# One gate projection and a small modulation product moved within the rounds of an attention and expert-routing kernel

### Which function is being tuned?

```python
x = hidden_states                                   # [4, 1024, 256], float32
sa, ca, ga, sb, cb, gb = split(silu(c) @ wmod)      # six modulation rows for each batch
ga, gb = bounded away from zero at 0.25, sign kept
h = layernorm(x) * (1 + ca) + sa
q, k, v, gate = h @ Wq.T, h @ Wk.T, h @ Wv.T, h @ Wg.T      # 8 heads of 32
q, k = rope(q), rope(k)
kv, ksum, vsum = einsum('bshd,bshe->bhde', k, v), k.sum(1), v.sum(1)
o = (q @ kv * scale + vsum) / (q . ksum * scale + 1024) + depthwise_conv5(v)
x = x + ga * ((o * gate) @ Wo.T)
h = layernorm(x) * (1 + cb) + sb                    # second norm
w = softmax(h @ router.T); top 6 of 32 by (w + bias), renormalised
x = x + gb * (sum over chosen experts of w_e * ffn_e(h) + shared_ffn(h))
```

### Which lines change?

In rounds 1 to 3 the logits run in two blocks of 16 products around `turn_v(1)`, with no gate projection among them. The first half of the gate projection comes behind the key-value product, ahead of the turning of the rows, and still goes to `ps_wide[:, 1]`. ScalarE copies the first half of the values between its two first taps of the convolution, not after both, and copies the gate after the exponentials. The wait for the gate's copy stands ahead of the second numerators only. In round 0 the second half of the values is turned into `ps_wide[:, 1]` at once, without a wait for the first half's copy, ahead of the gate projection; the second modulation columns come behind the key-value product, and VectorE takes them after the mask.

```diff
@@ ScalarE
-                def copy_v(hf):
+                def copy_v(hf, banks):
                     act.wait_ge(s_kvt, b * HALVES + hf + 1)
                     nc.scalar.copy(v_sb[:, hf * TPH:(hf + 1) * TPH, :, 0:P],
-                                   ps_kv[:].rearrange("p a (t c n) -> p (a t) c n", c=C, n=P)).then_inc(s_kvc, 1)
+                                   banks.rearrange("p a (t c n) -> p (a t) c n", c=C, n=P)).then_inc(s_kvc, 1)
...
-                    first_tap()
-                    copy_v(0)
+                    first_tap(0)
+                    first_tap(1)
+                    copy_v(0, ps_kv[:])
+                    copy_v(1, ps_wide[:, 1])
                     copy_g(0, ps_wide[:, 0])
-                    copy_v(1)
                     copy_vrow()
...
                 if front and back:
                     copy_vt(1, ps_wide[:, 0])
-                    first_tap()
-                    copy_v(0)
-                    copy_v(1)
-                    copy_g(0, ps_wide[:, 1])
+                    first_tap(0)
+                    copy_v(0, ps_kv[:])
+                    first_tap(1)
+                    copy_v(1, ps_kv[:])
                     copy_vrow()
                 if back:
                     exponentials()
+                if front and back:
+                    copy_g(0, ps_wide[:, 1])
+                if back:
                     copy_rows(0)
@@ TensorE
+                def logits(first_pair, end):
+
+                    pe.wait_ge(s_h2t, a * PAIRS + PAIRS)
+                    for t in range(2 * first_pair, 2 * end):
+                        for d in range(C):
+                            last = mm(ps_narrow[:, 0, t * E:(t + 1) * E], h2t[:, d, t * P:(t + 1) * P], wr[:, d, :],
+                                      start=(d == 0), stop=(d == C - 1))
+                    if end == PAIRS:
+                        last.then_inc(s_lg, 1)
...
                         pe.wait_ge(s_vt, 1)
-                        turn_v(0)
+                        turn_v(0, ps_kv)
                         pe.wait_ge(s_vt, 2)
+                        pe.wait_ge(s_qkread, 4)
+                        turn_v(1, ps_wide[:, 1])
                         project(wg, h1t, 0, ps_wide[:, 0], s_gp)
-                        pe.wait_ge(s_kvc, 1)
-                        turn_v(1)
-                        second_columns()
...
                         pe.wait_ge(s_vt, b * HALVES + 1)
-                        turn_v(0)
-                        pe.wait_ge(s_qkread, b * 4 + 4)
-                        among_logits(wg, h1t, 0, 1, s_gp)
+                        turn_v(0, ps_kv)
+                        logits(0, 2)
+                        pe.wait_ge(s_kvc, b * HALVES + 1)
+                        turn_v(1, ps_kv)
+                        logits(2, PAIRS)
...
                     last.then_inc(s_kv, 1)
+                    if first:
+                        second_columns()
                     if back:
+                        project(wg, h1t, 0, ps_wide[:, 1], s_gp)
                         turn_rows(0)
                         turn_rows(1)
 
                     pe.wait_ge(s_kvm, b + 1)
+                    numerators(0)
                     pe.wait_ge(s_g, b * HALVES + 1)
-                    numerators(0)
                     numerators(1)
@@ VectorE
                     convolve_by_chunk(range(1, 3))
+                    mask_kv()
                     second_columns()
-                    mask_kv()
```

More of the change, by code:

```diff
@@ L713, in body, with first_tap @@
                 a = b - 1
-                def first_tap():
+                def first_tap(c):
                     act.wait_ge(s_vt, b * HALVES + HALVES)
[L718 to L721, removed]
+                    nc.scalar.activation(lepe[:, c], vt[:, c, 0:S], ACT.Identity, bias=lb[:, c:c + 1],
+                                         scale=lw[:, c, 0:1]).then_inc(s_tap, 1)
                 def copy_h2(p):
@@ L983, in turn, with turn_v @@
                     last.then_inc(done, 1)
-                def turn_v(hf):
+                def turn_v(hf, banks):
                     for i in range(TPH):
@@ L990, in turn_v @@
                             at_col = (i % 2) * D + c * P
-                            last = nc.tensor.transpose(ps_kv[:, i // 2, at_col:at_col + P], vt[:, c, cols], ident)
+                            last = nc.tensor.transpose(banks[:, i // 2, at_col:at_col + P], vt[:, c, cols], ident)
                     last.then_inc(s_kvt, 1)
@@ L1039, in among_logits @@
                         pe.wait_ge(s_h2t, a * PAIRS + PAIRS)
-                        if front and i == 2:
-                            pe.wait_ge(s_kvc, b * HALVES + 1)
-                            turn_v(1)
                         for t in (2 * i, 2 * i + 1):
```

### What did one profiled run look like?

How to read it: one execution, slowest core, us unless ns; L and a number is a source line. 1 busy time by engine, 2 the same in 40 slices (tenths; PEclk the granted TensorE clock), 3 DMA queues, 4 the chain that set the end, 5 groups by cost and what they waited for, 6 DMA issues and landing times.

```text
span 752.3 us, 13386 instructions
## 1 busy us (share of the span) xinstructions
PE 714.2 (95%) x4366; PEld 585.2 (78%) x4366; DVE 475.5 (63%) x1212; ACT 393.0 (52%) x930; POOL 410.6 (55%) x420
## 2 busy tenths in 40 slices
PE   4998999999998999989999999999999999999993
PEld 3666678577677566569999999998999999998451
DVE  3887889789899627335555444444444454446998
ACT  6575756865671553136665665554656565653000
POOL 0000000677777777777777777777666566666100
PEclk9999999999999999999999999999999999999997
DMA  9510010243343999377777788657765676679995
GB/s 323 179 64 0 1 57 1 105 179 117 129 179 125 387 411 366 124 232 224 250 259 250 258 253 285 221 181 228 227 203 174 190 214 198 189 252 388 400 411 184
DMA packets 82748, 158.30 MB, mean 210 GB/s; under 512 B 14446, under 2 KB 55667, under 8 KB 82424
## 3 DMA queue, kind: packets, MB, share of 16 engines
q1 hardware_dynamic: 58472, 96.60, 39.0%
q0 software_dynamic: 19968, 56.67, 20.2%
q10 hardware_dynamic: 4240, 4.19, 1.6%
HBM read 88.02 MB, written 73.57 MB: 215 GB/s over the span
## 4 chain that ended last, share of the span: by engine, by line
PE 56%; POOL 23%; DVE 9%; issue 8%; DMA 2%; ACT 1%; SPq 0%; DVEq 0%; POOLq 0%
POOL expert_rows L563 20%; PE ps_wide L1269 16%; PE ps_wide L1284 12%; PE ps_kv L1269 8%; PE ps_narrow L1257 6%; PE ps_wide L1029 3%; POOL expert_outs L594 3%; PE ps_wide L1022 2%; PE ps_kv L1365 1%; DVE arena L1859 1%; PE ps_narrow L1365 1%; DVE arena L1598 1%; PE ps_kv L1197 1%; DMA arena<-expert_rows 1%; PE ps_wide L905 1%
## 5 line engine op out<-in xcount | busy, mean ns | idle before, releaser
L563 POOL DMA_INDIRECT expert_rows<-arena,slot_i x192 | 192.8, 1004 | 191.6 <-DVE arena L1584 133.3
L594 POOL DMA_INDIRECT expert_outs<-arena,meta x224 | 217.7, 972 | 95.8 <-DVE arena L1808 50.2
L834 ACT COPY arena<-arena 128x512 f32 x224 | 127.4, 615 | 139.8 <-PE ps_narrow L1257 134.3
L1808 DVE TENSOR_SCALAR arena<-ps_wide,meta 128x256 f32<-128x256 f32 x224 | 98.1, 480 | 120.4 <-PE ps_wide L1284 119.8
L1269 PEld LDWEIGHTS ps_wide<-arena 128*128 128x128 f32 x1200 | 145.4, 192 | 4.1 <-ACT arena L817 0.2
L1269 PE MATMUL ps_wide<-arena 128*128 128x128 f32 x1200 | 146.4, 275 | 0.0
L1284 PE MATMUL ps_wide<-arena 128*128 x448 | 115.3, 380 | 1.3 <-issue 0.7
L1284 PEld LDWEIGHTS ps_wide<-arena 128*128 128x128 f32 x448 | 76.5, 190 | 7.7 <-issue 1.9
L1269 PEld LDWEIGHTS ps_kv<-arena 128*128 128x128 f32 x592 | 71.8, 192 | 1.9
L1269 PE MATMUL ps_kv<-arena 128*128 128x128 f32 x592 | 72.2, 275 | 0.0
L817 ACT COPY arena<-ps_narrow 128x512 f32<-128x512 f32 x112 | 64.7, 578 | 11.2 <-PE ps_narrow L1257 11.2
(11 more groups left out here) (244 smaller groups left out, 1049.4 us busy)
## 6 DMA issues: line engine op xcount, KB each, us to landing
arena<-expert_rows SPq DMA_DIRECT2D x224, 160.0 KB, 3.1
arena<-expert_outs SPq DMA_DIRECT2D x48, 512.0 KB, 12.3
arena<-w_experts SPq DMA_DIRECT2D x32, 384.0 KB
expert_rows<-pad_row SPq DMA_DIRECT2D x33, 160.0 KB, 5.2
expert_outs<-arena,meta POOLq DMA_INDIRECT x224, 3.2
out<-x ACTq DMA_DIRECT2D x7, 512.0 KB, 10.8
x<-x SPq DMA_DIRECT2D x3, 1024.0 KB, 11.0
h_cols<-arena SPq DMA_DIRECT2D x6, 512.0 KB, 3.6
```

What stands on the lines that cost most here:

```text
L563: nc.gpsimd.indirect_dma_start(rows, bass.IndirectOffsetOnAxis(ap=slots_i[b % 2][:, t, k:k + 1], axis=0), hrows[b % 2][:, t, :], None, bou ...
L594: nc.gpsimd.indirect_dma_start(outs, bass.IndirectOffsetOnAxis(ap=meta_i[:, j % METAS, 1:2], axis=0), yb[j % OUTS], None, bounds_check=las ...
L834: last = nc.scalar.copy(wgu[:, j % 4:j % 4 + 1, :], wall[:, bass.ds(expert[j], 1), 0:DOWN])
L1808: v.tensor_scalar(yb[j % OUTS], ps_wide[:, 1, p % 2, j % DUO * D:(j % DUO + 1) * D], meta[:, j % METAS, 0:1], None, ALU.mult).then_inc(s_y ...
```

### How long did it take before?

| what | value |
|---|---|
| median of 3 runs | 755.63 us (755.05 to 756.16) |
| profiled execution | 754.34 us, span 752.3 us |
| TensorE busy | 714.2 us, 95% of the span |
| VectorE, ScalarE, GpSimd busy | 475.5, 393.0, 410.6 us |
| granted TensorE clock, mean | 0.994 |
| chain that ended last | TensorE 56%, GpSimd 23% (of it 20% the row writes of line 563), VectorE 9% |
| half a gate projection in one piece, round 1 | 120.81 to 124.24 us, where TensorE's next work starts |
| gate projection among the logits, round 1 | from 97.28 to 105.08 us, `turn_v(1)` of 0.87 us within |
| eight of the 32 products of the logits | 0.81 us from start to the next start |
| `choose`, round 1 | 110.52 to 114.80 us on VectorE |
| one indirect row write, to the start of the next | 1.28 us |

### What did the forecast say?

TensorE's work and GpSimd's row writes were taken to meet at the expert blocks, which TensorE bounds to the end. The sum was 755.6 - 1.0 - 1.0 = 753.6 us, range 751.8 to 755.5 us.

### Did it help?

The edit cost 0.74% of the run time.

The kernel after takes 760.27 us (median of 13 runs, 754.89 to 766.06) against 755.30 us (13 runs, 754.15 to 756.29): 0.7% slower, ratio 1.0074, 95% interval 1.0047 to 1.0100. The spread is part of the result: 11.2 us between its runs, 2.1 us between those of before. Its profiled execution took 761.34 us with a span of 759.4 us.

A forecast was written before the change was run, and what follows sets the result against it.

The forecast's parts named there:

- The failed step: TensorE, rounds 1 to 3: a new wait of about 1.2 us before `turn_v(1)`, for ScalarE's copy ending near 100.0 us.
- two waits of 0.41 us: TensorE, round 1: the 0.41 us wait for the mask and another 0.41 us ahead of the ranks would go.
- come out about even: TensorE, rounds 1 to 3: two 0.41 us waits and about 0.25 us saved, against a new wait of about 1.2 us.
- both chains: TensorE's work and GpSimd's row writes, meeting where the expert blocks start; round 0 was to gain 1.0 us on both.
- GpSimd's first row write: Round 1: VectorE's waits go, about 1.0 us is left at the slots, and GpSimd starts 2.0 us earlier.
- the whole gain of 2.0 us: Expert blocks: their start moves by what both chains gain, 1.0 and 1.0 us, and TensorE-bound blocks carry it to the end.
- a rival at 757.5 us: Rounds 1 to 3: wait before `turn_v(1)` nearer 2 us, gate copy holds second numerators, TensorE loses 2 us; slower had 0.09.

### Why was the prediction wrong?

It forecast 753.6 us; the kernel takes 760.27 us against 755.30 us.

**The main cause.** The change makes TensorE wait 0.95 us ahead of the turning of the values' second half, between two blocks of narrow logit products, in each of rounds 1 to 3. Behind that wait the granted clock falls to half, 1.2 GHz, and the rest of the logits and the key-value product run slow: the product takes 5.73, 6.10 and 6.06 us where it took 3.77 us before. With one spare 128x512 product of 0.86 us put into that wait, the order of all other work unchanged, the key-value product is back at 3.77 us in all three rounds and the time is 756.77 us, 3.5 us less. With a wait of 2.76 us ahead of the output projection of round 0 filled as well, by three such products, it is 754.32 us, another 2.5 us less. These 6.0 us are the whole loss of 5.0 us and a little more.

**Where the loss is made.** With only round 0 changed the kernel took 755.31 us, ratio 0.9999 (0.9989 to 1.0008) to before. With only rounds 1 to 3 changed it took 758.84 us, ratio 1.0043 (1.0025 to 1.0060). The two together, 3.7 us, do not make up the 5.0 us of the whole change, whose runs spread over 11 us; what the rest is stays open.

**The failed step.** The prediction saw the wait. It named its cause (the copy of the values' first half, which the turning needs, ends too late), gave it 1.2 us (0.95 us measured), and set it against two waits of 0.41 us, for the mask and for the ranks, that would go and 0.25 us saved by running the gate projection in one piece, so that TensorE's rounds 1 to 3 "come out about even". The waits of 0.41 us did go. What failed is the price: the wait was counted as the time in it, and the clock behind it was put at nothing, with all work at the durations of the rows of before, which were taken at full clock. Behind the wait 3.4, 5.0 and 3.4 us were lost to the clock in the profiled execution.

The Trainium skill, "TensorE: Matmul & The Clock Gate", Part 1, tells of a clock that passes half or all of its pulses, 1.2 or 2.4 GHz, by how busy TensorE has lately been. The trace agrees: behind the wait of round 1 the granted clock is 1.00 up to about 102.5 us, 0.50 to about 109.4 us and 1.00 again, and the values between are means over a change.

**Round 0.** The prediction counted 1.0 us gained here on both chains. The wait for the mask ahead of the numerators, 1.25 us before, is gone, and they start at 52.78 us for 53.97 us. The output projection, which VectorE releases, starts 0.7 us earlier, or 1.1 us when counted from the first turning of values, which this execution began 0.35 us later. Up to there the forecast held. But it let the wait ahead of that projection move along unchanged. TensorE gained more than VectorE, the wait grew from 2.27 to 2.76 us, and the clock fell at its end, near 65.0 us: the projection took 5.15 us instead of 3.69 us. The same fall, 5.27 us, came with round 0 changed alone, and that kernel gained nothing. With the wait filled by three products the projection took 3.69 us.

**GpSimd's first row write.** 2.0 us earlier was forecast; it came 3.0 us later (136.77 us for 133.78 us). The clock had cost 1.5 us in round 0, and in round 1 VectorE, which gives the slots, waited 2.74 us for the slow key-value product. With the waits of rounds 0 to 3 filled it came at 132.70 us, and counted from the first turning of values in round 0 it was 2.1 us earlier than before. That is the size that was forecast, once the clock held in rounds 0 and 1.

**From there to the end.** The forecast carried the whole gain of 2.0 us through to the end, and this was a second miss. Even with the waits of rounds 0 to 3 filled the kernel is only 0.7 us faster, 754.32 us for 755.02 us, ratio 0.9993 (0.9983 to 1.0002), which is not clear of noise. In its profiled execution the first rounds began 1.04 us later, the row writes up to the first load of blocks took 1.1 us longer, TensorE waited 0.95 and 0.99 us for rows, and the clock fell at that place too. In all four profiled kernels that had the wait of rounds 1 to 3 filled the clock fell within or just behind such waits for rows, in three of them for 3.4 us; with half of the moved projection as the filling it was 6.8 us, from 331.4 to 338.2 us. In the profiled execution of before it did not fall there. How the missing time divides among these was not tried.

**The other side.** The prediction named a rival at 757.5 us: the wait ahead of the turning would be nearer 2 us, and the later copy of the gate would hold the second numerators. It had the right place, but made the wait longer instead of making the work behind it slower, and the wait was 0.95 us. It would not have reached the measured time either.

**The spread.** The runs of the kernel after differ in their mean granted clock: the slowest (766.06 us) has 0.971, the fastest (754.89 us) has 0.985, and runs of before lie between 0.992 and 0.995. The order is not strict, as the highest clock, 0.989, goes with 758.4 us. That the falls cost more in some executions than in others fits this and was not traced run by run. In the profiled one the same 0.95 us wait was followed by slow stretches of 6.8, 10.2 and 6.8 us.

### What carries over to other kernels?

On an engine whose clock depends on its own activity, a new wait of a microsecond can cost several: look at the granted clock of the stretch behind it before counting busy time. When work is taken out from between small products, leave some of it where the next wait will be; in this kernel half of the moved projection left in the wait held the clock in rounds 1 to 3 and brought 760.27 us to 756.06 us with no work added. In this case a wider spread between runs than before, with more busy time for the same instructions, pointed to the clock. And look again after the repair: work that came early to the expert blocks idled there, and the clock fell at that place instead.

### What did the runs show of the hardware?

- A wait of 0.95 us between narrow products was followed by half clock in rounds 1, 2 and 3 of both profiled kernels that had it. A wait of 2.26 or 2.27 us ahead of the output projection of round 0 was followed by none, in both profiled kernels that had it, and with waits of 2.74 to 2.76 us at the same place the clock fell, in all five. Waits of 0.50 and 0.76 us near 281 us were followed by half clock in one profiled kernel (1.97 us for products of 1.09 us); the same products behind waits of 0.51 and 0.75 us, in the kernel before, were not. The length of the wait by itself does not decide.
- The clock can fall after TensorE has gone back to work: in round 1 it ended its wait at 100.84 us, and the granted clock stood at 1.00 until about 102.5 us. In round 0 of the same execution it fell near 65.0 us, within the wait that ended at 65.44 us.
- Narrow products without a pause held the clock: with 48 products of 32 columns in place of 32 and the wait, it stayed at 1.00 in rounds 1 to 3.
- Work added on the busiest engine made the kernel faster: three wide products of 0.86 us in round 0 and one in each of rounds 1 to 3, 6.0 us less.
